# Attention and RWKV layer chain on one core: column-tiled readout, a reordered projection stage, contiguous stacks, per-batch starts

**Profile.** How to read it: one execution, slowest core, us unless ns; L and a number is a source line. 1 busy time by engine, 2 the same in 40 slices (tenths; PEclk the granted TensorE clock), 3 DMA queues, 4 the chain that set the end, 5 groups by cost and what they waited for, 6 DMA issues and landing times.

```text
span 509.2 us, 6723 instructions
## 1 busy us (share of the span) xinstructions
PE 393.4 (77%) x2512; PEld 265.5 (52%) x2512; DVE 296.9 (58%) x626; ACT 216.8 (43%) x473; POOL 151.9 (30%) x104
## 2 busy tenths in 40 slices
PE   1517668859888999699979899998989996685624
PEld 0401423626574768367645665674657564663613
DVE  1126126246565977497859586976786355655611
ACT  0200243563554357336834763476346546124001
POOL 7100100110434052415241813254042407225240
PEclk9999999768966899599859977996897699678555
DMA  8160050060314032403422150305030012003000
GB/s 272 85 144 1 24 122 1 3 144 1 95 52 94 5 92 67 89 12 86 117 40 55 41 135 2 94 14 124 0 95 10 2 44 50 11 3 91 10 1 11
DMA packets 35953, 29.74 MB, mean 58 GB/s; under 512 B 3536, under 2 KB 33616, under 8 KB 35792
## 3 DMA queue, kind: packets, MB, share of 16 engines
q1 hardware_dynamic: 35776, 25.86, 21.0%
q10 hardware_dynamic: 144, 3.45, 1.7%
HBM read 20.78 MB, written 8.39 MB: 57 GB/s over the span
## 4 chain that ended last, share of the span: by engine, by line
PE 38%; DVE 18%; issue 13%; POOL 10%; DMA 9%; ACT 7%; SPq 3%; POOLq 0%; ACTq 0%
DMA k_stack<-stacks 7%; DVE top L809 5%; PE o_bank L550 5%; POOL v_rep L765 4%; PE r_two L501 3%; PE r_one L369 3%; PE h_sum L446 3%; PE o_bank L363 3%; PE r_one L356 3%; PE a_even L412 3%; DVE mixed L872 2%; DVE ruk L888 2%; PE a_odd L389 2%; SPq L318 2%; POOL rstd_a L751 2%
## 5 line engine op out<-in xcount | busy, mean ns | idle before, releaser
L809 DVE TENSOR_REDUCE top<-a_even 128x2 f32<-128x512 f32 x64 | 44.0, 688 | 44.6 <-PE a_even L412 32.6
L626 ACT ACTIVATE probs<-h_even 128x512 f32<-128x512 f32 x64 | 38.4, 599 | 54.6 <-PE h_even L434 29.1
L772 POOL TENSOR_TENSOR hrs<-hvar,mhalf 128x32 f32<-128x32 f32 x8 | 44.4, 5546 | 40.8 <-DVE hvar L929 40.8
L412 PE MATMUL a_even<-k_stack,q_stack 62*128 62x256 bf16 x128 | 31.6, 338 | 30.5 <-DMA k_stack<-stacks 25.7
L809 DVE TENSOR_REDUCE top<-a_odd 128x2 f32<-128x512 f32 x64 | 43.6, 682 | 12.9 <-PE a_odd L412 12.9
L626 ACT ACTIVATE probs<-h_odd 128x512 f32<-128x512 f32 x64 | 38.6, 603 | 17.2 <-PE h_odd L434 16.4
L903 DVE TENSOR_TENSOR_SCAN st<-dec_rep,v_rep 128x1024 f32<-128x1024 f32 x16 | 39.4, 2465 | 10.8 <-ACT dec_rep L697 5.4
L446 PE MATMUL h_sum<-probs,v_pad 128*32 128x256 f32 x512 | 41.8, 455 | 0.0
L765 POOL TENSOR_TENSOR v_rep<-v_rep,rk 128x1016 f32<-128x1016 f32 x16 | 40.1, 2504 | 0.0
L550 PEld LDWEIGHTS o_bank<-W,st 128*128 128x128 f32 x256 | 37.1, 228 | 1.8 <-POOL st L769 1.2
L550 PE MATMUL o_bank<-W,st 128*128 128x16 f32 x256 | 36.7, 288 | 1.1 <-POOL st L769 1.1
(11 more groups left out here) (160 smaller groups left out, 825.9 us busy)
## 6 DMA issues: line engine op xcount, KB each, us to landing
v_rep<-values SPq DMA_DIRECT2D x16, 511.5 KB, 5.4
W<-in_weights ACTq DMA_DIRECT2D x1, 3368.0 KB, 11.1
stacks<-parts SPq DMA_DIRECT2D x16, 192.0 KB, 2.3
q_stack<-stacks SPq DMA_DIRECT2D x16, 192.0 KB, 3.5
k_stack<-stacks SPq DMA_DIRECT2D x16, 192.0 KB, 4.6
stacks<-parts SPq DMA_DIRECT2D x16, 128.0 KB, 1.9
xin<-in_x SPq DMA_DIRECT2D x8, 128.0 KB, 2.2
xin<-in_ctx SPq DMA_DIRECT2D x8, 128.0 KB, 2.3
```

The costliest lines, as they stand in the source:

```text
L412: mm = pe.matmul(a_score[head % 2][:, j * T:(j + 1) * T], q_stack[g.p][e:e + TOP_ROWS, head // 2, j * 128:(j + 1) * 128], k_stack[g.p][e:e ...
L626: act.activation(flat(probs[turn % PROBS][:, :, :]), h_score[HEAD_ORDER[turn] % 2][:, :], ACT.Exp, scale=SCORE_SCALE).then_inc(s_probs, 1)
L772: pool.tensor_tensor(hrs[:, :], hvar[:, :], mhalf[:, :], ALU.pow).then_inc(s_hrs, 1)
L809: dve.tensor_reduce(top[:, :, head], a_score[head % 2][:, :].rearrange("p (a t) -> p a t", a=2), AX.X, ALU.max).then_inc(s_top, 1)
```

**Starting point.**

- median of 3 runs: 508.41 us
- the profiled execution: 510.99 us
- its span, first to last instruction: 509.2 us
- mean granted TensorE clock: 0.824
- busy: PE, DVE, ACT, POOL: 393.4, 296.9, 216.8, 151.9 us

**Computes.**

```
layer 0 (per batch; C=128 channels, T=256 positions, 16 heads of 8):
  q, kv = layer_norm((x + pos)^T), layer_norm((ctx + pos)^T)
  Q, K, V = q@Wq, kv@Wk, kv@Wv
  r = softmax(Q K^T / sqrt(8)) V @ Wo + q
  out0 = (gelu(layer_norm(r)@W1 + b1)@W2 + b2 + r)^T
layer 1 (per batch; 128 tokens, E=256, 32 heads of 8, RWKV-6 form):
  xn = ln(x); sx = shift(xn) - xn; five mixes xn + sx*(stack_i + tanh((xn + sx*maa_x)@w1)@w2_i)
  r, k, v, gate g, decay w = exp(-exp(time_decay + tanh(..)@..))
  scan over tokens: out = r . (u * k v + s);  s = k v + w * s
  x += (group_norm(out) * silu(g)) @ Wo^T
  x += sigmoid(xr@Wr^T) * (relu(xk@Wk^T)^2 @ Wv^T)     (after a second ln and shift)
```

**Change tried.** Four things change together.

1. **Readout.** The mask becomes `heads`, 2 x 32 columns, and is now the weights; `st` streams through, 256 columns at a time, into four column tiles of 32, the two halves accumulated. The result (4 x 32 partitions, 256 columns) is copied by ACT and turned by two PE transposes. `bonus` accumulates likewise.
2. **Order.** `qn` and `v_pad` get three buffers, and stage a of batch n+1 stands ahead of the maxima of batch n: `top`(n) waits for `left` and `v_pad` of n+1, and `centre`(n) for the guard of n-2.
3. **Stacks.** The columns of Wq and Wk are permuted and `stacks` is laid out so that each of the 48 rows that a `stack` DMA reads is 4096 bytes in one run. The spills lose their broadcast: 12 DMAs of 64 KB per batch in place of 6 of 64 to 192 KB.
4. **Guard.** PE transposes the fp32 maxima and DVE splits them from PSUM; the ACT copy and `ident_bf` go.

The single period is replaced by a start per stage and batch (`BEGIN`), and all offsets are new. For batches 3 on, SP now has `guard`(n) ahead of the `parts` spill and the stack of n+1. DVE has `scan`, `rst_high`, `x1`, `left`, `norm1`, `top` 0 and 1, `xh1`, `heads` in this order; PE has `bonus`, `read` 0, `scores` 1, `top` 0 and 1, `read` 1, `turn_read`.

```diff
-PERIOD = 730
+BEGIN = {
+    "a": (0, 516, 1450, 2311, 3056, 3784, 4503, 5224),
+    "g": (1541, 2452, 3232, 3965, 4632, 5355, 6096, 6856),
+    "h": (2395, 3135, 3868, 4576, 5300, 6034, 6762, 7507),
+    "r": (3077, 3800, 4519, 5244, 5978, 6692, 7433, 8294),
+    "o": (3856, 4576, 5303, 6037, 6752, 7513, 8354, 9406),
+}
+    "a": {
+        "SP": {"load": 0, "spill": (530, 598, 956), "stack": 1021},
+        "PE": {"centre": 615, "var": 686, "spread": 756, "qk": 788, "v": 815},
+        "DVE": {"var_a": 682, "nrm": 726, "left": 834, "parts": 1072},
+    "g": {
+        "SP": {"guard": 12},
+        "PE": {"top": (0, 7, 44, 44, 133, 150, 201, 228, 266, 295, 305, 324, 342, 364, 373, 385), "guard": 411},
+        "DVE": {"top": (3, 8, 83, 86, 130, 153, 202, 271, 282, 282, 317, 325, 349, 373, 383, 385), "guard": 408},
...
-        qn = two("qn", [128, T])
+        qn = [sb(f"qn{n}", [128, T]) for n in range(3)]
-        v_pad = two("v_pad", [128, 2, H0, QUAD])
+        v_pad = [sb(f"v_pad{n}", [128, 2, H0, QUAD]) for n in range(3)]
-        guard = sb("guard", [128, 2, 2, H0], BF16)
-        guard_t = sb("guard_t", [2 * H0, T], BF16)
+        guard = sb("guard", [H0, 2, T], BF16)
+        read = sb("read", [128, 2, NT])
-        stacks = nc.dram_tensor("stacks", (2, 2, C, PRODUCTS, T), BF16, kind="Internal").ap()
+        stacks = nc.dram_tensor("stacks", (2, 2, 2 * D0, PRODUCTS, H0 // 2, T), BF16, kind="Internal").ap()
...
-                            rows = which[part]
-                            sp.dma_start(stacks[a.p, side, :, rows, :], parts[:, part, side, None, :].broadcast_to([128, len(range(PRODUCTS)[rows]), T])
-                                         ).then_inc(s_spilled[a.p], 16)
+                            for row in range(PRODUCTS)[which[part]]:
+                                sp.dma_start(stacks[a.p, side, :, row], parts[:, part, side, :]).then_inc(s_spilled[a.p], 16)
...
-                                         stacks[a.p, side].rearrange("(i e d) r t -> e (d r) i t", e=2, d=D0)[e]).then_inc(s_stacked[a.p], 16)
+                                         stacks[a.p, side, e * D0:(e + 1) * D0].rearrange("d r i t -> (d r) i t")).then_inc(s_stacked[a.p], 16)
...
-                    if a.n >= 1:
-                        pe.wait_ge(s_guard_c, a.n)
+                    if a.n == 1:
+                        pe.wait_ge(s_left, 1)
+                        pe.wait_ge(s_v_padded, 1)
+                    if a.n >= 2:
+                        pe.wait_ge(s_guard_c, a.n - 1)
...
-                            pe.wait_ge(s_v_padded, g.n + 1)
-                            pe.wait_ge(s_left, g.n + 1)
+                            pe.wait_ge(s_v_padded, min(g.n + 2, B))
+                            pe.wait_ge(s_left, min(g.n + 2, B))
...
-                        for d in range(S1):
-                            mm = pe.matmul(o_bank[:, (half * S1 + d) * 16:(half * S1 + d + 1) * 16], st[:, half, d, :], w("heads"),
-                                           start=True, stop=True)
+                        for pair in range(4):
+                            mm = pe.matmul(o_bank[pair * 32:(pair + 1) * 32, 0:E], w("heads", half * H1, H1),
+                                           st[:, half, pair * 2:pair * 2 + 2, :].rearrange("p d t -> p (d t)"), start=half == 0, stop=half == 1)
                         if half == 1:
-                            mm.then_inc(s_att, 1)
+                            mm.then_inc(s_read, 1)
+                if o := due(at, "PE", "turn_read"):
+                    pe.wait_ge(s_read_sb, o.n + 1)
+                    for odd in range(2):
+                        mm = pe.transpose(o_bank[:, odd * 128:(odd + 1) * 128], read[:, odd, :], ident)
+                    mm.then_inc(s_att, 1)
...
+                    if a.n >= 1:
+                        act.wait_ge(s_spilled[1 - a.p], dma(BATCHES[a.n - 1], 12))
...
+                if o := due(at, "ACT", "read"):
+                    act.wait_ge(s_read, o.n + 1)
+                    act.activation(flat(read[:, :, :]), o_bank[:, 0:E], ACT.Copy).then_inc(s_read_sb, 1)
...
-                    dve.wait_ge(s_top, g.n * H0 + H0)
-                    dve.tensor_scalar(guard[:, :, 0, :], top[:, :, :], -1.0, None, ALU.mult).then_inc(s_guard_high, 1)
+                    dve.wait_ge(s_guard_T, g.n + 1)
+                    dve.tensor_scalar(guard[:, 0, :], a_even[0:H0, 0:T], -1.0, None, ALU.mult).then_inc(s_guard_high, 1)
```

More of the change, by code:

```diff
@@ L51 @@
 NW_A = WCOL["W1"][0]
-PERIOD = 730
-AT = {
-    "SP": {
-        "load": 0, "spill": (1447, 1447, 1447), "stack": 1490, "guard": 2173, "values": 3421, "v_rep": (3497, 3622), "store": 4368,
-    },
[L60 to L66, removed]
-    },
[L68 to L72, removed]
-    },
-    "POOL": {
-        "zsum": 1564, "rstd_a": 1906, "rstd_h": 3270, "rstd1": 3428, "kv": (3908, 3963), "rst_low": 4118, "hrs": 4437, "rstd2": 4455,
-    },
[L77 to L82, removed]
@@ new lines @@
+BEGIN = {
[5 rows of a table added]
+}
+AT = {
+    "a": {
+        "SP": {"load": 0, "spill": (530, 598, 956), "stack": 1021},
+        "PE": {"centre": 615, "var": 686, "spread": 756, "qk": 788, "v": 815},
+        "ACT": {"dev": 608, "affine": 706, "high": 723, "v_pad": 766, "middle": 1051},
+        "POOL": {"zsum": 588, "rstd_a": 1069},
+        "DVE": {"var_a": 682, "nrm": 726, "left": 834, "parts": 1072},
+    },
+    "g": {
+        "SP": {"guard": 12},
+        "PE": {"top": (0, 7, 44, 44, 133, 150, 201, 228, 266, 295, 305, 324, 342, 364, 373, 385), "guard": 411},
+        "DVE": {"top": (3, 8, 83, 86, 130, 153, 202, 271, 282, 282, 317, 325, 349, 373, 383, 385), "guard": 408},
+    },
+    "r": {
+        "SP": {"values": 0, "v_rep": (0, 117)},
[3 rows of a table added]
+        "DVE": {"norm1": 109, "xh1": 151, "sx1": 201, "mix": (354, 367, 389), "mixed": 403, "ruk": 667, "gate": 1032, "scan": (685, 755),
+            "rst_high": 790},
+    },
+    "o": {
+        "SP": {"store": 908},
+        "PE": {"bonus": 23, "read": (34, 71), "turn_read": 81, "turn_att": 329, "o_wo": 382, "turn2": 437, "ff_in": 614, "ff_out": 659},
+        "ACT": {"read": 0, "ag": 347, "xt2": 478, "kk": 571},
+        "POOL": {"hrs": 467, "rstd2": 810},
+        "DVE": {"heads": 99, "attn": 301, "agg": 330, "x2": 374, "xh2": 427, "xkr": 461, "y": 660, "yo": 690},
+    },
+    "h": {
+        "PE": {"scores": (0, 38, 91, 91, 106, 126, 150, 163, 201, 268, 311, 342, 344, 352, 388, 400), "sums": (131, 343, 417, 425), "turn_sums": 455,
+            "turn_ctx": 498, "wo": 509, "h_centre": 562, "h_var": 567, "h_spread": 628, "ffn1": 696, "ffn2": 716},
+        "ACT": {"probs": (2, 2, 60, 76, 107, 169, 235, 238, 259, 290, 338, 359, 362, 364, 403, 438), "sums": 458, "ctxn": 522, "h_dev": 526,
+            "fn": 606, "to_gelu": 574, "gelu": 638, "to_exp": 661},
+        "POOL": {"rstd_h": 944},
+        "DVE": {"ctxq": 461, "res": 529, "var_h": 577, "nrm_h": 638, "x1": 733},
@@ L98, with places @@
 BATCHES = [Batch(n) for n in range(B)]
+def places():
+    for stage, engines in AT.items():
+        for engine, ops in engines.items():
+            for op, offsets in ops.items():
+                for i, offset in enumerate(offsets) if isinstance(offsets, tuple) else ((None, offsets),):
+                    for batch in BATCHES:
+                        yield (engine, op, i, BEGIN[stage][batch.n] + offset), batch
+PLACES = dict(places())
 def due(at, engine, op, i=None):
-    offset = AT[engine][op]
-    n, rest = divmod(at - (offset if i is None else offset[i]), PERIOD)
-    return BATCHES[n] if rest == 0 and 0 <= n < B else None
+    return PLACES.get((engine, op, i, at))
 def ticks():
-    last = max(max(o) if isinstance(o, tuple) else o for ops in AT.values() for o in ops.values())
-    return range(last + (B - 1) * PERIOD + 1)
+    times = [place[3] for place in PLACES]
+    return range(min(times), max(times) + 1)
 def build(nc, x, ctx_in, weights, vecs, pos, first, out):
@@ L543, in _ @@
                     pe.wait_ge(s_done, o.n + 1)
-                    for side in range(2):
-                        mm = pe.matmul(o_bank[:, E + side * 16:E + side * 16 + 16], ruk[o.p][:, side, :], w("heads"), start=True, stop=True)
+                    for half in range(2):
+                        pe.matmul(o_bank[:, E:E + H1], ruk[o.p][:, half, :], w("heads", half * H1, H1), start=half == 0, stop=half == 1)
                 for half in range(2):
@@ L970 @@
 PROBS = 8
-SETUP = 7
+SETUP = 6
 CONSTS = 16 * 3
-PADS = 2 + 8
+PADS = 3 + 12
 def by_quads(a):
```

72 lines of the change are left out of this document (33 added, 39 removed), and 3 rows, old and new, of the table AT.

**Forecast.** A loop of maxima, guard, stage a and stack DMA waits bounded the kernel; DVE's chain would next. Fill -3.3, next interval -6.1, five periods -23.5 and tail -3.4 make -36.3: 472 us, 8-in-10 range 457 to 489.

**Outcome.** New time over old: 0.9265, so faster.

The changed kernel took 475.73 us, the median of 4 runs (470.13 to 478.21), against 510.73 for the kernel before on the same chip; the ratio is 0.9265 with a 95% interval of 0.9094 to 0.9437. In a second comparison it took 474.98 (472.18 to 476.03) against 507.49, ratio 0.9445 (0.9345 to 0.9544). So it is some 5.5 to 7.5% faster; the forecast was 472. The ratios take the faster executions of each kernel alone, the medians take all. The profiled execution took 478.21 us, with a span of 476.4.

What follows compares the result with a forecast made beforehand.

Steps and rivals of the forecast that it cites:

- the maxima stretch: DVE from first to last maximum of a batch: 21.7 us busy plus 0.5 to 2.6 idle, 22.2 to 24.3.
- the stretch behind `nrm`: DVE from `nrm` through the scan, `left` and x1 to `norm1`: 6.7 us, after taking out 0.7 for `parts`.
- The term of -23.5: Five steady periods, summed on DVE: 42.8 us each against 47.5 before, -4.7 a period.
- From the last maximum to `nrm`: DVE's middle stretch, holding the guard, `centre` and a queued `rstd_a`: 12.6 us as before, order kept.
- The readout, priced at 0 in the steady part: PE's readout takes 2.1 us for 3.7, hidden behind a DVE bound; 1.6 a period if uncovered.
- The stacks, priced at 0: Spills and stack DMAs after the last maximum: 13.4 us with a landing of 3, needed at 19.3, 6 in hand.
- The guard, priced at 0: Guard ahead of `centre`: two larger DVE operations, one ACT copy less; 0, bound -0.4 to +0.6 us a period.
- Fill and tail: First maxima +5.5, those of batch 1 then -8.8, net -3.3; next interval -6.1; tail readouts -1.9 and -1.5, together -3.4 us.
- The stack chain: Rival: SP's spills and stack DMAs still end last, landing or queue 4 us over cover: 494 us; chance 0.07.
- one DMA engine: Rival: each `stack` DMA falls on a single DMA engine, period 74 us, about 690 us; chance 0.05 with anything like it.
- some gain came in the period: Answers the rival of no gain in the period, other engines' waits absorbing it: about 500 us; chance 0.07.
- Scores and sums set the maxima stretch: Rival: in-order PE, not DVE, sets that stretch; period 45.7 us, 486 us in all; chance 0.19.

Runs made afterwards that it cites:

- the third experiment: Changed kernel with the stacks of before (six spills that repeat rows, stack read in 512 byte runs): 470.61 us, ratio 0.9283 to the kernel before.

**Why the prediction was right, and where it was wrong.**

**Direction and size.** Right: 472 for 475.7 and 475.0, well inside the range. The mechanism of the order held: stage a of the next batch takes the place of the DMA wait, and maxima are released by DVE. In three of the five periods the sum of DVE's chain is the period, and there the maxima stretch (22.2 to 24.3 forecast, 23.4 to 24.5 measured) and the stretch behind `nrm` (6.7, and 6.6 to 6.8) came out as worked out.

How near the number is owes something to luck. The term of -23.5 takes 42.8 from one period of 47.5, where the five before average 48.4: five periods of 42.8 would be 28.1 less than 242.1, and the forecast about 467. That slip and ends that gained 6.2 more than forecast stand against periods that came out 2.8 too long each. Of the prediction's own signs, its "42 to 44" for the period was missed (44.0 to 46.9, and over 46 in two of the five, which it had named as a sign of being wrong). The others held in the period that was read: clock 1.00, DVE idle 1.8 us of the maxima stretch for 2.6, a gap of 0.50 before the transposes, and from batch 1 on no maximum that waits for the stack.

**The period, mis-sized by 2.8 us.** The step that failed reads: "From the last maximum to `nrm`: 279.04 to 291.66 = 12.6 ... the new lists keep that order". They don't. `spread` moved behind `ff_out`, which waits for a table load on ACT, and the term is 14.1 to 15.1 in the three periods that have an `ff_out` there, 6.4 us in all. Moving `spread` back gave 11.0 to 13.9. The diff had the two offsets; I checked `rstd_a` on POOL and not the place of `spread` on PE.

The rest, some 8 of the 14 us by which the five periods exceed 5 x 42.8, lies mostly in two periods that the prediction took to be like the others. The maxima of batch 2 took 27.4 us with the clock at 0.50 for half of them, and 11.6 passed behind `nrm`. The period of batch 6 has no stage a in it at all, since batch 7 has already passed it, and still took 44.0: what sets it is not the sum of the prediction. I haven't taken these two apart.

**The readout, priced at 0 in the steady part.** Here the total was right for a partly wrong reason. The prediction puts the half-clock stretch to the wait for the DMA: "that stretch follows such a gap". It does in the earlier trace rows, but the clock was gone earlier. Two windows of the kernel before, in the stretch ahead of that DMA wait (which ends at 258.90):

```profile
249.00:251.90 2.90, 2.90 (x27) 2.65 (x28) 1.87 (x7) 2.42 (x7) 0.55 (x1) 0.89 0.59 172
251.90:255.90 4.00, 3.94 (x27) 1.23 (x26) 3.69 (x11) 2.75 (x6) 0.86 (x1) 0.50 0.96 209
```

PE is busy throughout, runs the second readout half at 249.81, and is at 0.50 before it waits for anything. There were two causes, each enough by itself for a stretch at half clock among the maxima. Taking the readout's away alone changes nothing (504.3 with the wide mask), since the clock falls behind the DMA wait. The 504.7 with the new readout say less, because its wait of 2.31 us for the ACT copy stands ahead of the fall there. Taking the DMA wait away alone leaves the clock down behind the readout, and most of the gain with it (497.1, and 503.8 with the new stacks). Only both together free it. The sentence "the slow stretch behind the DMA wait should mostly go" came true because the change did both. By my working the kernel with the old readout would have been at about 475 + 3; it was at 503.8.

**The stacks, priced at 0.** Right in this order, as the third experiment shows, with the cover that was named. The landing of 3 was wrong: 4.3. The Trainium skill, "DMA: Bandwidth & Descriptors", section "Anatomy of one DMA", which has the fixed part of a transfer mostly in the write receipt, was nearer (4.6 by the prediction's reading of it); that section is written for DMAs that GpSimd issues, and these come from SyncE. And the price without cover was much higher than the 3.9 us of issues alone suggest: 36 us over the kernel.

**The guard, priced at 0 with "-0.4 to +0.6 a period".** Right in this order by 0.16 us. In the old order the same guard, with the new buffers, costs 6 to 7 us in each of the last four periods (534.7 against 504.7). The bound counted the guard's own operations and not what is queued behind its wait on DVE. That this is `xkr` held up by `v_rep` is read from the trace; no run moved `xkr` alone.

**Fill and tail.** The first maxima came 4.0 later (39.45 for 35.43), forecast 5.5, and those of batch 1 9.3 sooner after them, forecast 8.8: together 5.3 for 3.3. The next interval gained 7.1 for 6.1; I haven't taken these apart. In the tail the two readouts gained 2.2 and 1.3, forecast 1.9 and 1.5; the other 1.4 us of its 4.9 were not looked for.

**Rivals.** The stack chain is not last, one DMA engine does not carry a stack (4.3 us), and some gain came in the period. "Scores and sums set the maxima stretch" gave 45.7 a period, close to the 45.6 measured, but its mechanism is refuted for the periods of batches 3 to 5: the excess lies behind the last maximum, where the experiment on `spread` removed most of it, and not in the stretch. For the maxima of batch 2, where DVE waited 3.11 us for PE, it isn't ruled out.

**What to carry to other kernels.**

Ahead of a half-clock stretch, cut the windows fine enough to see when the clock fell, and what PE ran until then: a wait seen next to it may come after. Where two causes each bring the clock down, taking away one shows little or no gain, so a part that "does nothing" by itself must be tried again once the other is gone. A part that is free under cover needs its uncovered price written beside it, with what stands behind its wait in each in-order list.
